# 1,024-token window attention: centring folded into the projection and the residual, LayerNorm statistics in column tiles, tokens turned on VectorE

**Trace summary.** How to read it: one execution, slowest core, us unless ns; L and a number is a source line. 1 busy time by engine, 2 the same in 40 slices (tenths; PEclk the granted TensorE clock), 3 DMA queues, 4 the chain that set the end, 5 groups by cost and what they waited for, 6 DMA issues and landing times. The chain is left out here.

```text
span 4994.7 us, 120428 instructions
## 1 busy us (share of the span) xinstructions
PE 4698.4 (94%) x45990; PEld 3092.4 (62%) x45990; DVE 4049.3 (81%) x6550; ACT 4013.5 (80%) x6874; POOL 1214.2 (24%) x870
## 2 busy tenths in 40 slices
PE   2899999997999999999999999999999999999953
PEld 1677777764666666666666666666666666666633
DVE  5788888884888888888888888888888888888833
ACT  0677777775888888888888888888888888888844
POOL 0455555551111111211211121121111112112100
PEclk9999999997999999999999999999999999999976
DMA  6566666652112112112211211221121121122168
GB/s 230 137 160 165 164 162 159 158 139 57 44 52 56 47 48 58 51 48 53 58 45 51 56 50 47 57 58 44 53 56 46 50 56 53 47 55 58 33 264 362
DMA packets 282594, 448.09 MB, mean 90 GB/s; under 512 B 77616, under 2 KB 195888, under 8 KB 279344
## 3 DMA queue, kind: packets, MB, share of 16 engines
q1 hardware_dynamic: 264624, 386.39, 28.2%
q10 hardware_dynamic: 16400, 28.38, 1.5%
q0 software_dynamic: 1008, 25.69, 1.2%
HBM read 156.83 MB, written 77.87 MB: 47 GB/s over the span
## 5 line engine op out<-in xcount | busy, mean ns | idle before, releaser
L1127 DVE CUSTOM_DVE_ANT_0 g_score<-g_s_ps,gbias 128x1024 f32<-128x1024 f32 x1568 | 1917.7, 1223 | 560.7 <-PE g_s_ps L991 546.3
L1083 ACT ACTIVATE g_probs<-g_score,row_min 128x1024 f32<-128x1024 f32 x1568 | 1801.3, 1149 | 338.7 <-DVE row_min L1127 320.5
L975 PEld LDWEIGHTS g_t_ps<-ident,g_probs 128*128 128x128 f32 x12544 | 1452.0, 141 | 367.6 <-issue 84.6
L975 PE MATMUL g_t_ps<-ident,g_probs 128*128 128x128 f32 x12544 | 1644.6, 274 | 5.4 <-DVE g_probs_t L1137 2.7
L1137 DVE COPY g_probs_t<-g_t_ps 128x512 f32<-128x512 f32 x1568 | 1075.4, 686 | 2.8 <-PE g_t_ps L975 2.8
L1074 ACT ACTIVATE g_probs_t<-g_t_ps 128x512 f32<-128x512 f32 x1568 | 931.4, 594 | 110.4 <-PE g_t_ps L975 104.7
L991 PE MATMUL g_s_ps<-g_kstack,g_qstack 128*128 128x512 f16 x3136 | 942.5, 382 | 13.3 <-DMA g_qstack<-g_ql 13.3
L1018 PE MATMUL g_o_ps<-g_probs_t,g_vals 128*32 128x256 f32 x12544 | 839.2, 385 | 1.0 <-DVE g_probs_t L1137 0.9
L991 PEld LDWEIGHTS g_s_ps<-g_kstack,g_qstack 128*128 128x128 f16 x3136 | 243.3, 98 | 666.9 <-issue 371.7
L1183 POOL TENSOR_SCALAR fin<-g_y,out_b_g 128x512 f32<-128x512 f32 x98 | 153.4, 1565 | 1955.0 <-issue 1651.9
L1018 PEld LDWEIGHTS g_o_ps<-g_probs_t,g_vals 128*32 128x32 f32 x12544 | 327.7, 109 | 268.5 <-issue 132.7
(11 more groups left out here) (138 smaller groups left out, 5804.0 us busy)
## 6 DMA issues: line engine op xcount, KB each, us to landing
stack<-parts SPq DMA_DIRECT2D x1024, 98.0 KB
chunk<-in_x SPq DMA_DIRECT2D x49, 512.0 KB, 8.3
strip<-in_x SPq DMA_DIRECT2D x32, 784.0 KB, 7.3
net<-done_strip SPq DMA_DIRECT2D x32, 784.0 KB, 4.4
tokens<-net SPq DMA_DIRECT2D x49, 512.0 KB, 4.1
g_kstack<-g_kh SPq DMA_DIRECT2D x392, 64.0 KB, 2.0
g_kstack<-g_kl SPq DMA_DIRECT2D x392, 64.0 KB, 2.0
g_qstack<-g_qh SPq DMA_DIRECT2D x392, 64.0 KB, 2.0
```

The costliest lines, as they stand in the source:

```text
L975: mm = t.transpose(t_ps[:, k, m * P:(m + 1) * P], probs[:, b, at:at + P], c["ident"][:, :])
L1083: a.activation(probs[:, b, :], score[:, b, :], ACT.Exp, bias=row_min[:, b:b + 1], scale=-1.0, accum_out=row_sum[:, p, s:s + 1]).then_inc(e ...
L1127: v_.tensor_tensor_reduce(score[:, b, :], s_ps[:, b, :], c["gbias"][:, h, at:at + GW, :].rearrange("p r c -> p (r c)"), 1.0, 3.0e38, ALU.a ...
```

**Old kernel.**

| | before |
|---|---|
| median of 3 executions | 4994.71 us (4993.55 to 4996.59) |
| profiled execution, its own time | 4997.02 us |
| its span | 4994.7 us |
| TensorE (PE) matmuls busy | 4698.4 us, 94% |
| VectorE (DVE) busy | 4049.3 us, 81% |
| ScalarE (ACT) busy | 4013.5 us, 80% |
| GpSimd (POOL) busy | 1214.2 us, 24% |
| DMA, mean rate over the span | 90 GB/s |

**Computes.**

```python
def layernorm(x, g, b, eps=1e-05):
    mu = x.mean(-1, keepdims=True)
    var = ((x - mu) ** 2).mean(-1, keepdims=True)
    return (x - mu) * jax.lax.rsqrt(var + eps) * g + b

def mha(x, qkv_w, proj_w, proj_b, rel_table, rel_idx):
    B, N, D = x.shape
    hd = D // NUM_HEAD
    qkv = (x @ qkv_w.T).reshape(B, N, 3, NUM_HEAD, hd).transpose(2, 0, 3, 1, 4)
    q, k, v = (qkv[0], qkv[1], qkv[2])
    attn = jnp.einsum('bhnd,bhmd->bhnm', q, k) * hd ** 0.5
    bias = rel_table[rel_idx.reshape(-1)].reshape(N, N, NUM_HEAD).transpose(2, 0, 1)
    attn = jax.nn.softmax(attn + bias[None], axis=-1)
    out = jnp.einsum('bhnm,bhmd->bhnd', attn, v).transpose(0, 2, 1, 3).reshape(B, N, D)
    return out @ proj_w.T + proj_b

def tblock(x, ...):
    net = mha(x, qkv_w, proj_w, proj_b, rel_table, rel_idx) + x
    net = layernorm(net, ln_g, ln_b)
    return (net @ fc1_w.T + fc1_b) @ fc2_w.T + fc2_b + net
```

**Patch.**

- The centring matrix is multiplied into the output projection's weights and its bias in the setup (for both blocks), and the residual that is added is the window less its mean over channels. The turn `cz` goes away. GpSimd now squares (`square`), and subtracts the mean where it had added the bias; VectorE adds the bias as it reads `pj`.
- The mean (`mn`, once a window) and the variance (`var`) are made with 32 columns of the 1/128 matrix, in four column tiles of TensorE, each with a quarter of the tokens. Each result lies in 32 equal rows for its quarter. ScalarE reads quarter-width tiles; a transfer writes four rows to DRAM, and a second one reads them back to all 128 partitions.
- Tokens are loaded in four transfers as 32 x 32 blocks, each run 32 channels (128 bytes), and VectorE turns the blocks with its 32 x 32 transpose straight into `win`. The turn `w`, with its transposes on TensorE and its copies on ScalarE, goes away. 13 turns are left, in the steps listed.

```diff
-KINDS = ("w", "var", "y", "k", "q", "r", "pj", "cz", "v", "o", "t")
-
-
-GRID_TURNS = [("w", 0, 1, 0), ("var", 0, -1, 0), ("w", 1, 1, 0), ("y", 0, -1, 0), ("k", 0, 1, 0),
-              ("pj", 1, -1, 0), ("k", 1, 1, 0), ("cz", 1, -1, 0), ("q", 0, 1, 0), ("var", 1, -1, 0),
-              ("q", 1, 1, 0), ("y", 1, -1, 0), ("v", 0, 1, 0), ("pj", 0, 0, 0), ("cz", 0, 0, 0), ("v", 1, 1, 0)]
-
-TURN_STEPS = range(1, 32, 2)
+KINDS = ("w", "mn", "var", "y", "k", "q", "r", "pj", "cz", "v", "o", "t")
+
+
+GRID_TURNS = [("y", 0, -1, 0), ("k", 0, 1, 0), ("k", 1, 1, 0), ("mn", 0, 0, 0), ("pj", 1, -1, 0),
+              ("q", 0, 1, 0), ("var", 1, -1, 0), ("q", 1, 1, 0), ("v", 0, 1, 0), ("y", 1, -1, 0),
+              ("v", 1, 1, 0), ("pj", 0, 0, 0), ("var", 0, 0, 0)]
+
+TURN_STEPS = [3, 5, 7, 8, 11, 13, 14, 17, 19, 21, 23, 27, 30]
+WIN_STEPS = [1, 3]
...
                 t.matmul(ps[:, 2 + n, 0:P], center[:, :], gm_t[p][:, :], start=True, stop=True)
+                t.matmul(ps[:, 2 + n, P:P + 1], center[:, :], c["proj_b"][p][:, :], start=True, stop=True)
...
+                link(v.tensor_copy(c["proj_b"][p][:, :], ps[:, 2 + n, P:P + 1]))
+                link(v.tensor_reduce(proj_sum[p][:, :], c["proj_t"][p][:, :], AX_X, ALU.add))
+                link(v.tensor_scalar(proj_sum[p][:, :], proj_sum[p][:, :], -1.0 / P, None, ALU.mult))
+                link(v.tensor_scalar(c["proj_t"][p][:, :], c["proj_t"][p][:, :], proj_sum[p][:, 0:1], None, ALU.add))
...
-    tokens = sb("tokens", [P, TPP, P])
+    tokens = sb("tokens", [P, GT])
...
+    mean_s = sb("g_mean_s", [P, GT // TILE_COLS])
+    lnv = sb("g_lnv", [P, HALF // TILE_COLS])
+    rstd_s = sb("g_rstd_s", [P, HALF // TILE_COLS])
     rstd = sb("g_rstd", [P, HALF])
     y = sb("g_y", [P, HALF])
...
 
                 if positive(w):
-                    sp.wait_ge(made["w"], 2 * w)
-                src = net1_tokens[bass.ds((w // GN_) * GW, GW), bass.ds((w % GN_) * (GW // TPP), GW // TPP), :]
-                sp.dma_start(tokens[:, :, :].rearrange("p t c -> p (t c)"), src).then_inc(tokens_in, 16)
+                    sp.wait_ge(win_made, 2 * w)
+                for g in range(P // SQUARE):
+                    first = ((w // GN_) * GW * HW + (w % GN_) * GW) * P + g * SQUARE
+                    src = bass.AP(net1.tensor, first, [[P, GW], [HW * P, GW], [1, SQUARE]])
+                    sp.dma_start(tokens[g * SQUARE:(g + 1) * SQUARE, :].rearrange("i (t j) -> i t j", j=SQUARE), src
+                                 ).then_inc(tokens_in, 16)
...
+            def mean(w):
+
+                sp.wait_ge(taken["mn"], w + 1)
+                if positive(w):
+                    sp.wait_ge(mean_in, 16 * w)
+                sp.dma_start(token_rows[0, :].rearrange("(a t) -> a t", a=TILE_COLS),
+                             mean_s[0:P:SQUARE, :]).then_inc(mean_out, 16)
+                sp.wait_ge(mean_out, 16 * (w + 1))
+                if positive(w):
+                    sp.wait_ge(taken["pj"], 2 * w)
+                sp.dma_start(res[:, :], bass.AP(token_rows.tensor, 0, [[0, P], [1, GT]])).then_inc(mean_in, 16)
+
+            def spread_rstd(v, half):
+
+                n = count(v, half)
+                sp.wait_ge(rstd_made, n)
+                if positive(n - 1):
+                    sp.wait_ge(rstd_in, 16 * (n - 1))
+                sp.dma_start(token_rows[1, 0:HALF].rearrange("(a t) -> a t", a=TILE_COLS),
+                             rstd_s[0:P:SQUARE, :]).then_inc(rstd_out, 16)
+                sp.wait_ge(rstd_out, 16 * n)
+                if positive(n - 1):
+                    sp.wait_ge(taken["y"], n - 1)
+                sp.dma_start(rstd[:, :], bass.AP(token_rows.tensor, GT, [[0, P], [1, HALF]])).then_inc(rstd_in, 16)
+
             def body(w, wh, p):
                 if there(w - 1, NWIN):
                     inverse(w - 1, 1)
...
 
                     sp.wait_ge(split_done, split_count("k", 1, w + 1))
                     restack(sp, kstack[1 - p], kh, kl, slice(0, GT), K_COPIES, k_stacked)
+                if there(w, NWIN):
+                    mean(w)
+                if there(w - 1, NWIN):
+                    spread_rstd(w - 1, 1)
                 if there(w, NWIN):
                     inverse(w, 0)
                 if there(w + 1, NWIN):
...
                     store(w - 1, 1)
                 if there(w + 2, NWIN):
                     load(w + 2)
+                if there(w, NWIN):
+                    spread_rstd(w, 0)
 
             load(0)
...
-                if kind == "w":
-
-                    t.wait_ge(tokens_in, 16 * (v + 1))
-                    for n in range(TPP // 2):
-                        mm = t.transpose(m_ps[:, n * P:(n + 1) * P], tokens[:, half * TPP // 2 + n, :], c["ident"][:, :])
-                elif kind in ("k", "q"):
+                if kind in ("k", "q"):
                     if kind == "k" and half == 0:
-                        t.wait_ge(taken["w"], count(v, 1))
+                        t.wait_ge(win_made, count(v, 1))
                     at = 0 if kind == "q" else P
                     mm = t.matmul(m_ps[:, :], qkv_t[:, at:at + P], win[1 - p][:, cols], start=True, stop=True)
                 elif kind == "v":
...
                 elif kind == "pj":
                     t.wait_ge(taken["r"], count(v, half))
                     mm = t.matmul(m_ps[:, :], proj_t[:, :], att[:, :], start=True, stop=True)
-                elif kind == "cz":
-                    t.wait_ge(taken["pj"], count(v, half))
-                    mm = t.matmul(m_ps[:, :], c["center"][:, :], z[:, :], start=True, stop=True)
+                elif kind == "mn":
+                    t.wait_ge(win_made, count(v, 1))
+                    n = GT // TILE_COLS
+                    for a in range(TILE_COLS):
+                        mm = t.matmul(m_ps[SQUARE * a:SQUARE * (a + 1), 0:n], c["mean_w"][:, 0:SQUARE],
+                                      win[p][:, a * n:(a + 1) * n], start=True, stop=True)
                 elif kind == "var":
-                    t.wait_ge(taken["cz"], count(v, half))
-                    mm = t.matmul(m_ps[:, :], c["mean_w"][:, :], sq[:, :], start=True, stop=True)
+                    t.wait_ge(sq_made, count(v, half))
+                    n = HALF // TILE_COLS
+                    for a in range(TILE_COLS):
+                        mm = t.matmul(m_ps[SQUARE * a:SQUARE * (a + 1), 0:n], c["mean_w"][:, 0:SQUARE],
+                                      sq[:, a * n:(a + 1) * n], start=True, stop=True)
                 else:
                     mm = t.matmul(m_ps[:, :], mlp_t[:, :], z[:, :], start=True, stop=True)
                 mm.then_inc(made[kind], 1)
...
-                if kind == "w":
-
-                    a.wait_ge(made["w"], count(v, half))
-                    if positive(v - 1):
-                        a.wait_ge(res_made, v - 1)
-                    dst = win[1 - p][:, :].rearrange("p (t j) -> p j t", j=TPP)
-                    a.activation(dst[:, half * TPP // 2:(half + 1) * TPP // 2],
-                                 m_ps[:, :].rearrange("p (j t) -> p j t", t=P), ACT.Copy).then_inc(taken["w"], 1)
-                elif kind in ("k", "q"):
+                if kind in ("k", "q"):
                     n = split_count(kind, half, v)
                     if positive(n - 1):
                         a.wait_ge(split_done, n - 1)
...
                         a.wait_ge(group_done, (v - 1) * GPW)
                     n = QT // 2
                     a.activation(vals[1 - p][:, half * n:(half + 1) * n, :], m_ps[:, :], ACT.Copy).then_inc(taken["v"], 1)
-                elif kind == "cz":
-                    a.wait_ge(made["cz"], count(v, half))
-                    if positive(count(v, half) - 1):
-                        a.wait_ge(made["var"], count(v, half) - 1)
-                    a.activation(sq[:, :], m_ps[:, :], ACT.Square).then_inc(taken["cz"], 1)
+                elif kind == "mn":
+                    a.wait_ge(made["mn"], v + 1)
+                    if positive(v):
+                        a.wait_ge(mean_out, 16 * v)
+                    a.activation(mean_s[:, :], m_ps[:, 0:GT // TILE_COLS], ACT.Copy).then_inc(taken["mn"], 1)
                 elif kind == "var":
                     n = count(v, half)
                     a.wait_ge(made["var"], n)
-                    a.activation(lnv[:, :], m_ps[:, :], ACT.Ln, bias=c["eps"][:, 0:1]).then_inc(taken["var"], 1)
+                    a.activation(lnv[:, :], m_ps[:, 0:HALF // TILE_COLS], ACT.Ln,
+                                 bias=c["eps"][:, 0:1]).then_inc(taken["var"], 1)
                     a.wait_ge(taken["var"], n)
                     if positive(n - 1):
-                        a.wait_ge(taken["y"], n - 1)
-                    a.activation(rstd[:, :], lnv[:, :], ACT.Exp, scale=-0.5).then_inc(rstd_made, 1)
+                        a.wait_ge(rstd_out, 16 * (n - 1))
+                    a.activation(rstd_s[:, :], lnv[:, :], ACT.Exp, scale=-0.5).then_inc(rstd_made, 1)
...
```

(64 more changed lines are left out.)

**Estimate beforehand.** TensorE was taken to bound the attention windows. Freed steps saving 2.7 us less 1.2 given back left 1.5 us a window, 73 us in all; 4994.7 - 73 + 25 gave about 4947 us, range 4880 to 5060.

**Outcome.** About level: a run takes 0.19% less time than it did.

| | before | after |
|---|---|---|
| median | 4994.23 us (12 runs) | 4985.12 us (4979.74 to 4989.22, 12 runs) |
| ratio to before | | 0.9981, 95% interval 0.9974 to 0.9989 |
| span of the profiled execution | 4994.7 us | 4982.2 us |
| busy of the span: PE, DVE, ACT | 94%, 81%, 80% | 92%, 82%, 77% |
| first score starts | 1184.22 us | 1180.03 us |

What follows compares the result with a forecast made beforehand.

Steps and rivals of the forecast that it cites:

- The bound: Attention over 49 windows of 1,024 tokens: TensorE bounds, busy 73.30 of 73.30 us a window; VectorE 62.67, ScalarE 64.48.
- The relief: TensorE, each window: centring product 2.0 us, token transposes 1.2, variances about 1.5 saved, mean returns some 0.5; about 4.2 relieved.
- Freed steps: Attention steps losing their turn: 0.4 to 0.5 us gained for each of six, 2.7 us a window.
- the second term that failed: Given back, about 1.2 us a window: VectorE token transposes, 0.7 us each, in steps 1 and 3; mean product in a long step.
- Costs that come once: About 25 us once: first two token loads some 12 us more each, and the last normalisation adds a round trip.
- The strongest way to the other side: Late tokens in step 1 or delayed deviation spreading stall VectorE about 3 us each window; about 5090 us; slower 0.30.
- The sum: Whole kernel: 4994.7 less 73 us in the windows plus 25 us once, about 4947 us; faster 0.60.

**Why the size of the gain was forecast wrong.**

**The bound.** A window of the 1,024-token attention is 32 steps, and each step makes the scores of 128 queries in one head. The prediction said that TensorE bounds this stage and that the change takes about 4.2 us a window off it. The bound was right for most steps: TensorE showed no idle time in a window before (2399.28 of 2400 us busy in the middle of the run), and VectorE waited for 778 of 1,049 scores there. The relief was nearer to 3.8 us: the variance products in column tiles save 1.2 us a window and not 1.5. Most of the relief does not become time, and that was said too.

**Freed steps: the first term that failed.** A turn is one of the small jobs beside the scores (a projection, a mean, a variance, a turn of tokens), which share one bank of PSUM, the memory that TensorE writes its results to. The prediction counted 0.4 to 0.5 us for each of six steps that lose their turn, since VectorE needs about 1.9 us in any case, 2.7 us in all. The size for one step was right: in three of them the distance between scores fell from about 2.17 us (2.16 to 2.20) to 1.75. But the count of six was wrong. Step 1 held only token transposes before and stood at 1.75 us already. Steps 9 and 25 stand at 2.35 us before and after, because VectorE also reads an attention output there; only the step behind each became shorter, by 0.20 and 0.26 us. Together that is 1.7 us instead of 2.7. Step 5, which had token transposes too but takes up another turn, also stood at 1.76 us. Cutting the token turns of the old kernel to a quarter, on TensorE and on ScalarE, gained 0.40 us a window, all of it in other steps (3 and 7).

**Main cause of the outcome: the places of the three column-tile products, the second term that failed.** The prediction gave back 1.2 us a window: to the token turns on VectorE, bunched with other work in steps 1 and 3, and to one mean product in a long step. It did not count the two variance products, which the change also puts beside output products, nor the wait for the shared bank. The three steps with these products alone grew by 1.49 us. With the three products moved one step on, into steps without an output product, and nothing else changed, a window took 71.76 us instead of 73.11, and the kernel 4924 us, ratio 0.9859 to the kernel before (0.9843 to 0.9876), where the change as it stands has 0.9981. Their places cost 1.35 us a window, 61 us of the kernel by the medians (66 us by the profiled executions, which is 1.35 us in 49 windows). The token turns on VectorE, which had been blamed, cost next to nothing in their place: with 480 of the 512 columns of each left out, a window became 0.08 us shorter. The estimate of 0.7 us for one of these turns came out (702 ns), though the one row it named, 211 ns for 32 columns, does not give it.

**A number that came out by luck.** With the three products moved, the change gains 1.50 us a window, the very number that was forecast for the kernel as it stood. Two errors cancel in that: the freed steps brought 1.7 us and not 2.7, and 0.24 us was given back and not 1.2.

**How the places cost it.** A step with an output product (values by probabilities, 1.0 us) is already a long one, 2.41 us between scores, and TensorE ends last in it. A product put there lengthens it by about the time until the next product can start behind it, 0.46 us for the mean and 0.24 us for a variance: step 30, with a variance product and a free bank, came to 2.74 us, and moving it saved 0.22 us. Steps 8 and 14 also follow directly on a turn that uses the same PSUM bank, and ScalarE empties the bank only after its exponential. TensorE, which works in order, stood about 0.25 us for this each time (the product started 1.22 us behind the transposes and not 0.97) and held the output product and the next scores up: 3.10 and 2.88 us. With the mean product moved from step 8 to step 10, still beside an output product but with the bank free, 0.32 of the 0.69 us came back. The Trainium skill ("PSUM — Partial Sum Buffer", "PSUM bank collisions raise a hardware error") states that TensorE may not write a bank and quadrant while another engine reads it, so such a wait cannot simply be left out; no run here tried that.

**Costs that come once.** The prediction added 25 us: 12 us more for each of the first two token loads, now in 128-byte pieces, and the round trip through DRAM of the last normalisation. The 12 us had no measurement behind them, and no run shows them. The first load of the old and of the changed kernel, from its issue to its first use:

```profile
1144.96 0.61 SPq L884 DMA_DIRECT2D tokens<-net  x1
...
1149.08 1.12 PE L942 MATMUL g_m_ps<-ident,tokens 128*128 128x128 f32 x4 [10.28 <-DMA tokens<-net]
```

```profile
1142.46 2.17 SPq L898 DMA_DIRECT2D tokens<-net  x4
1147.21 1.30 DVE L1192 STREAM_TRANSPOSE win<-tokens 128x512 f32<-128x512 f32 x2 [10.34 <-DMA tokens<-net]
```

It is 4.12 us before and 4.75 us after, 0.6 us more and not 12. VectorE waited for tokens nowhere else, so the second load was hidden. And the two turns on VectorE end in 1.30 us, where the transposes and copies of the old start took until 1153.60, 4.5 us. From the stage's first instruction to the first score it is 39.3 us before and 37.6 after. The first score came 4.2 us earlier in the execution, but the other 2.5 us lie ahead of the stage and are no more than scatter: in the run of the old kernel with narrow token turns the stage, behind the same code, began 5.0 us earlier than in the old kernel (1139.99 and 1144.96). The last round trip was real, and something else paid for it: the last normalisation read its spread values 7.4 us after its input `z` was ready, and in the old kernel, which had no round trip but a centring product and a full-width variance product there, 7.6 us after. What follows the last score took 229.2 us before and 228.1 after.

**The strongest way to the other side,** late tokens or late spreading of the reciprocal deviation that stall VectorE in every window, did not happen. In the whole execution VectorE waited once for tokens, 10.3 us at the start of the stage, as long as TensorE before the change (10.28 us), and once for the reciprocal deviation, 7.4 us at the end.

**The sum.** Forecast were 73 us less in the windows and 25 us more once, 47 us less. The profiled executions show 7.2 us less between the first and the last score, and 5.3 us less outside of it, a good part of which is scatter. The direction held. Of the 1.35 us a window by which the forecast of 1.5 missed the measured 0.15, 1.0 us lies in the freed steps and the rest in what is given back. That this miss equals the 1.35 us that the places cost is chance. The 25 us once did not come either, so the total missed by less than the windows did.

**What to carry to other kernels.**

When work on the limiting engine is removed and small pieces are added, look at each step in which a new piece lands, not at the sum: here a piece of 0.24 or 0.46 us cost about its length where that engine ended last, and 0.02 us or less where VectorE did. A turn that shares a PSUM bank with the one directly before it also pays for the time at which the reader gets to the copy, so leave a step between them. Before counting a freed step, read its length in the old trace: of six, one was already short, and two were held by another engine.

**What the runs showed of the hardware.**

The four column tiles work side by side. In the changed kernel the mean product, 256 columns in each of four tiles, has the next product start 0.46 us behind it, and a full-width fp32 product of 512 columns holds the next one 0.86 us (3020.23 to 3021.09 in the timeline of the changed kernel). One behind the other, the 1,024 columns of the four tiles would take twice that, an estimated 1.7 us. The Trainium skill ("TensorE: Matmul & The Clock Gate", "Why this matters for your kernels") gives 2.38 times for three such tiles (32 output rows, 512 columns). The trace agrees that they run together, without a measurement of one tile alone.

Changing between 128 x 128 and 128 x 32 tiles costs TensorE about 0.1 us each time. With the three column-tile products moved, the mean product stands between full-size products:

```profile
3059.74 1.04 PE L1022 MATMUL g_t_ps<-ident,g_probs 128*128 128x128 f32 x8
...
3060.71 0.64 PE L1001 MATMUL g_m_ps<-win,mean_w 128*32 128x256 f32 x8
...
3061.28 0.61 PE L1038 MATMUL g_s_ps<-g_kstack,g_qstack 128*128 128x512 f16 x2
```

Into the tiles, it starts 0.97 us behind eight transposes, where a full-size product of the same run starts 0.87 us behind them (medians of all such places between 2000 and 4400 us). Out of them, the scores start 0.57 us behind the mean product, where in the changed kernel an output product, in tiles itself, starts 0.46 us behind it; behind a variance product it is 0.36 us against 0.24. The Trainium skill ("TensorEngine Tiling (Array Packing)", "Tiling Modes") states that a change of mode drains TensorE, and the trace agrees with that. The step stayed at 2.35 us all the same, as VectorE ended last in it.

Small pieces in the token load cost less than I had taken. The DMA issues of the changed kernel (count, KB each, median us to landing):

```profile
tokens<-net SPq DMA_DIRECT2D x196, 128.0 KB, 2.8
...
g_res<-token_rows SPq DMA_DIRECT2D x49, 512.0 KB, 3.6
...
g_rstd<-token_rows SPq DMA_DIRECT2D x98, 256.0 KB, 3.1
```

Each 128 KB in 128-byte pieces lands in 2.8 us, against 4.1 us for 512 KB in 4 KB rows before the change. The Trainium skill ("DMA: Bandwidth & Descriptors", "Specifications") puts the least size for full rate at 512 B. The trace agrees in the direction: the same 512 KB took 4.75 us from issue to first use and not 4.12. In the windows the load is hidden.
